# Token loop of a fused tokeniser, attention and feed-forward kernel: layer 1 of all quarters as whole fp32 matmuls, in rearranged PSUM banks

### Which function is being tuned?

```python
def _layer(x, A, W, b, g, be, m, v, relu):
    x = einsum('btvc,co->btvo', x, W)
    x = einsum('uv,btvo->btuo', A, x) + b
    x = (x - m) * (g * rsqrt(v + EPS)) + be
    return relu(x) if relu else x

h = mean_over_nodes(_layer(_layer(_layer(x, A, W0, ...), A, W1, ...), A, W2, ..., relu=False))
h = concatenate([h, txt], axis=1)
h = h + attention(layernorm(h))          # one head, D = 64
h = h + feed_forward(layernorm(h))       # 30 steps: tanh, sigmoid gate, layernorm, 64x64 matmul
```

### What does the change do?

Layer 1 takes one fp32 matmul for every quarter; the fp16 parts of z1 and of W1, and the matmuls and the VectorE and ScalarE instructions that made and used them, are gone. The z1 fp32 copy now has all four quarters. Layer 1 of pair 0 writes into banks 4 and 5, from which mix of pair 1 has been evicted; layer 1 of pair 1 keeps banks 6 and 7. Layer 0 is in the order pair 0, pair 1, with pair 0 at the start of a step and pair 1 after both mixes. ScalarE evicts the second half of y0 first and the fp32 copy last, and takes both evictions of mix in a row. For pair 1 GpSimd only halves, and VectorE sums 38 nodes instead of 19, in a reduction of its own; for pair 0 it sums 19. The waits follow. The diff, without signatures and semaphore declarations:

```diff
-                nc.scalar.activation(W1hi[:], w1[:], ACT.Identity, scale=sc[:, 7:8]).then_inc(hi_made, 1)
...
-                dve.wait_ge(hi_made, 2)
-                v_.scalar_tensor_tensor(W1lo[:], w1[:], sc[:, 7:8], W1hi[:], ALU.mult, ALU.subtract)
                 v_.tensor_scalar(W1s[:], w1[:], sc[:, 7:8], None, ALU.mult)
...
-        z1hi = sb("z1hi", [P, 2, PAIRS, GV], F16)
-        z1lo = sb("z1lo", [P, 2, PAIRS, GV], F16)
-        z1f = sb("z1_whole", [P, 2, PAIRS, GV])
+        z1f = sb("z1_whole", [P, 2, QUART, GV])
         y1 = sb("y1", [P, 2, QUART, GF, V])
...
-        pooled = sem("pooled")
-
-        Y0B, Z1B, Y1B = 0, 2, 6
+        pooled = [sem("pooled_first"), sem("pooled_second")]
+
+        Y0B, Z1B = 0, 2
+        Y1B = ((4, 5), (6, 7))
...
                 def mix(it, par, p):
 
-                    n = pair_unit(it, p)
-                    pe.wait_ge(y0lo_by_pool, y0_unit(it, p) + 1)
-                    pe.wait_ge(y0lo_by_dve, y0_unit(it, p) + 1)
-                    if late(n, 2):
-                        pe.wait_ge(z1lo_done, n - 1)
-                        pe.wait_ge(z1f_done, n - 1)
+                    n = unit(it, p)
+                    pe.wait_ge(y0lo_by_pool, n + 1)
+                    pe.wait_ge(y0lo_by_dve, n + 1)
+                    if late(it, 1):
+                        if p == 0:
+                            pe.wait_ge(z1f_done, it * QUART - 2)
+                        else:
+                            for i in range(2):
+                                pe.wait_ge(y1_done[i], unit(it - 1, 0) + 1)
                     for t in range(CHUNKS):
                         f0, w = SPAN[t]
                         for y, a in ((y0hi, AThi), (y0hi, ATlo), (y0lo, AThi)):
@@ -585,30 +576,27 @@
 
                 def layer1(it, par, p):
 
-                    n = pair_unit(it, p)
-                    pe.wait_ge(z1lo_done, n + 1)
-                    if late(n, 1):
-                        pe.wait_ge(y1_done[0], n)
-                    o = ps[:, Y1B, 0:GV]
-                    nc.tensor.matmul(o, W1hi[:], z1hi[:, par, p, :], start=True, stop=False)
-                    nc.tensor.matmul(o, W1hi[:], z1lo[:, par, p, :], start=False, stop=False)
-                    nc.tensor.matmul(o, W1lo[:], z1hi[:, par, p, :], start=False, stop=True).then_inc(y1_ready[0], 1)
-                    pe.wait_ge(z1f_done, n + 1)
-                    if late(n, 1):
-                        pe.wait_ge(y1_done[1], n)
-                    nc.tensor.matmul(ps[:, Y1B + 1, 0:GV], W1s[:], z1f[:, par, p, :], start=True, stop=True).then_inc(y1_ready[1], 1)
-
+                    for i in range(2):
+                        if p == 0:
+                            pe.wait_ge(z1f_done, it * QUART + 3 + i)
+                        else:
+                            pe.wait_ge(z1f_done, it * QUART + 3 + i)
+                            if late(it, 1):
+                                pe.wait_ge(y1_done[i], unit(it, p) - 1)
+                        nc.tensor.matmul(ps[:, Y1B[p][i], 0:GV], W1s[:], z1f[:, par, 2 * p + i, :],
+                                         start=True, stop=True).then_inc(y1_ready[i], 1)
+
+                layer0(0, 0, 0, 1)
                 layer0(0, 0, 1, 1)
-                layer0(0, 0, 0, 1)
 
                 def body(it, par, pair, last=False):
 
                     if not last:
-                        layer0(it + 1, 1 - par, 1, pair + 2)
+                        layer0(it + 1, 1 - par, 0, pair + 2)
                     mix(it, par, 0)
                     mix(it, par, 1)
                     if not last:
-                        layer0(it + 1, 1 - par, 0, pair + 2)
+                        layer0(it + 1, 1 - par, 1, pair + 2)
                     if late(it, 1):
                         layer1(it - 1, 1 - par, 1)
                     layer1(it, par, 0)
@@ -618,57 +606,59 @@
             @block.scalar
             def _(act):
                 def y0_high(it, par, p):
-                    act.wait_ge(y0_ready, y0_unit(it, p) + 1)
+                    act.wait_ge(y0_ready, unit(it, p) + 1)
                     if late(it, 1):
-                        act.wait_ge(y0lo_by_pool, y0_unit(it, p) - 1)
+                        act.wait_ge(y0lo_by_pool, unit(it, p) - 1)
+                    nc.scalar.activation(y0hi[:, par, p, HC:2 * HC], ps[:, Y0B + 1, 0:HC], ACT.Relu).then_inc(y0hi_done, 1)
                     nc.scalar.activation(y0hi[:, par, p, 0:HC], ps[:, Y0B, 0:HC], ACT.Relu).then_inc(y0hi_done, 1)
                     nc.scalar.activation(y0f[:, p, :], ps[:, Y0B, 0:HC], ACT.Relu).then_inc(y0f_done, 1)
-                    nc.scalar.activation(y0hi[:, par, p, HC:2 * HC], ps[:, Y0B + 1, 0:HC], ACT.Relu).then_inc(y0hi_done, 1)
 
                 def z1_high(it, par, p):
-                    act.wait_ge(z1_ready, pair_unit(it, p) + 1)
-                    nc.scalar.activation(z1hi[:, par, p, :], ps[:, Z1B + 2 * p, 0:GV], ACT.Identity).then_inc(z1hi_done, 1)
-                    nc.scalar.activation(z1f[:, par, p, :], ps[:, Z1B + 2 * p + 1, 0:GV], ACT.Identity).then_inc(z1f_done, 1)
-
+                    act.wait_ge(z1_ready, unit(it, p) + 1)
+                    for i in range(2):
+                        nc.scalar.activation(z1f[:, par, 2 * p + i, :], ps[:, Z1B + 2 * p + i, 0:GV],
+                                             ACT.Identity).then_inc(z1f_done, 1)
+
+                y0_high(0, 0, 0)
                 y0_high(0, 0, 1)
-                y0_high(0, 0, 0)
 
                 def body(it, par, pair, last=False):
                     if not last:
+                        y0_high(it + 1, 1 - par, 0)
+                    z1_high(it, par, 0)
+                    z1_high(it, par, 1)
+                    if not last:
                         y0_high(it + 1, 1 - par, 1)
-                    z1_high(it, par, 0)
-                    if not last:
-                        y0_high(it + 1, 1 - par, 0)
-                    z1_high(it, par, 1)
                 steps(act, body)
 
             @block.gpsimd
             def _(pool):
                 def y0_low(it, par, p):
-                    pool.wait_ge(y0f_done, y0_unit(it, p) + 1)
+                    pool.wait_ge(y0f_done, unit(it, p) + 1)
                     nc.gpsimd.tensor_tensor(y0lo[:, par, p, 0:HC], y0f[:, p, :], y0hi[:, par, p, 0:HC],
                                             ALU.subtract).then_inc(y0lo_by_pool, 1)
 
                 def halve(it, par, p):
 
-                    n = pair_unit(it, p)
+                    n = unit(it, p)
                     pool.wait_ge(y1_done[0], n + 1)
                     pool.wait_ge(y1_done[1], n + 1)
                     y = y1[:, par, 2 * p:2 * p + 2].rearrange("p q f v -> p (q f) v")
                     nc.gpsimd.tensor_tensor(y[:, :, U1:2 * U1], y[:, :, U1:2 * U1], y[:, :, 0:U1], ALU.add).then_inc(halved, 1)
-                    pool.wait_ge(halved, n + 1)
-                    nc.gpsimd.tensor_tensor(y[:, :, U2:V], y[:, :, U2:V], y[:, :, U1:U2], ALU.add).then_inc(quartered, 1)
-
+                    if p == 0:
+                        pool.wait_ge(halved, n + 1)
+                        nc.gpsimd.tensor_tensor(y[:, :, U2:V], y[:, :, U2:V], y[:, :, U1:U2], ALU.add).then_inc(quartered, 1)
+
+                y0_low(0, 0, 0)
                 y0_low(0, 0, 1)
-                y0_low(0, 0, 0)
 
                 def body(it, par, pair, last=False):
                     if not last:
-                        y0_low(it + 1, 1 - par, 1)
+                        y0_low(it + 1, 1 - par, 0)
                     if late(it, 1):
                         halve(it - 1, 1 - par, 0)
                     if not last:
-                        y0_low(it + 1, 1 - par, 0)
+                        y0_low(it + 1, 1 - par, 1)
                     if late(it, 1):
                         halve(it - 1, 1 - par, 1)
                 steps(pool, body)
@@ -678,52 +668,53 @@
             @block.vector
             def _(dve):
                 def y0_low(it, par, p):
-                    dve.wait_ge(y0hi_done, y0_unit(it, p) * 2 + 2)
+                    dve.wait_ge(y0hi_done, unit(it, p) * 2 + 1)
                     nc.vector.scalar_tensor_tensor(y0lo[:, par, p, HC:2 * HC], ps[:, Y0B + 1, 0:HC], 0.0,
                                                    y0hi[:, par, p, HC:2 * HC], ALU.max, ALU.subtract).then_inc(y0lo_by_dve, 1)
 
-                def z1_low(it, par, p):
-                    dve.wait_ge(z1hi_done, pair_unit(it, p) + 1)
-                    nc.vector.tensor_tensor(z1lo[:, par, p, :], ps[:, Z1B + 2 * p, 0:GV],
-                                            z1hi[:, par, p, :], ALU.subtract).then_inc(z1lo_done, 1)
-
                 def weigh(it, par, p, i):
 
-                    dve.wait_ge(y1_ready[i], pair_unit(it, p) + 1)
-                    nc.vector.scalar_tensor_tensor(y1[:, par, 2 * p + i].rearrange("p f v -> p (f v)"), ps[:, Y1B + i, 0:GV],
+                    if late(it, 2):
```

(61 more changed lines are left out.)

### What does the profiler show before the change?

The page is one execution under the profiler, slowest core; times in us unless marked ns, Lnnn a source line. Parts: engine busy times, 40 slices in busy tenths (PEclk is TensorE's granted clock), DMA queues, the critical chain, the costliest instruction groups (busy, mean ns, idle before and its releaser), DMA issues. The chain is left out here.

```text
span 1687.8 us, 64798 instructions
## 1 busy us (share of the span) xinstructions
PE 1570.6 (93%) x22603; PEld 1125.7 (67%) x22603; DVE 1408.3 (83%) x3354; ACT 1170.3 (69%) x2706; POOL 1348.5 (80%) x1500
## 2 busy tenths in 40 slices
PE   8599999999999999999999999999858699999999
PEld 8466666666666666666666666666557588888887
DVE  6388888888888888888888888888767899999998
ACT  3377777777777777777777777777525688888886
POOL 2388888888888888888888888888727788888887
PEclk9999999999999999999999999999979799999999
DMA  5200000000000000000000000000102000000001
GB/s 116 87 7 7 6 7 7 6 7 6 7 6 7 7 6 7 6 7 7 7 7 6 7 6 7 7 6 7 19 5 57 17 0 0 0 0 0 0 0 38
DMA packets 21670, 21.66 MB, mean 13 GB/s; under 512 B 12254, under 2 KB 19342, under 8 KB 21271
## 3 DMA queue, kind: packets, MB, share of 16 engines
q1 hardware_dynamic: 18554, 19.07, 4.3%
q0 software_dynamic: 1120, 1.44, 0.3%
q10 hardware_dynamic: 1972, 0.86, 0.3%
HBM read 14.43 MB, written 6.92 MB: 13 GB/s over the span
## 5 line engine op out<-in xcount | busy, mean ns | idle before, releaser
L693 DVE SCALAR_TENSOR_TENSOR y<-ps,negb,abar 128x375 f32<-128x375 f32 x820 | 477.4, 603 | 129.6 <-PE ps L595 125.2
L649 POOL TENSOR_TENSOR y0lo<-y_whole,y0hi 128x384 f16<-128x384 f32 x410 | 375.0, 915 | 146.1 <-ACT y_whole L625 132.4
L580 PE MATMUL ps<-AThi,y0hi 64*128 64x150 f16 (+1 forms) x4920 | 435.9, 217 | 6.4 <-POOL y0lo L649 4.0
L580 PE MATMUL ps<-AThi,y0lo 64*128 64x150 f16 (+1 forms) x4920 | 436.5, 215 | 0.0
L580 PE MATMUL ps<-ATlo,y0hi 64*128 64x150 f16 (+1 forms) x4920 | 436.2, 215 | 0.0
L624 ACT ACTIVATE y0hi<-ps 128x384 f16<-128x384 f32 x410 | 201.7, 492 | 328.9 <-PE ps L563 324.5
L658 POOL TENSOR_TENSOR y<-y 128x370 f32<-128x370 f32 x410 | 398.1, 971 | 8.3 <-DVE y L693 1.8
L1281 POOL TENSOR_TENSOR rs<-var,expo 128x8 f32<-128x8 f32 x180 | 313.9, 1754 | 50.7 <-DVE var L1348 50.7
L599 PE MATMUL ps<-z_whole,W1s 128*128 128x375 f32 x820 | 340.7, 497 | 0.1
L682 DVE SCALAR_TENSOR_TENSOR y0lo<-ps,y0hi 128x384 f16<-128x384 f32 x410 | 226.5, 553 | 75.2 <-ACT y0hi L626 75.2
L580 PEld LDWEIGHTS ps<-AThi,y0hi 64*128 64x128 f16 x4920 | 259.2, 94 | 21.6 <-issue 11.6
(11 more groups left out here) (199 smaller groups left out, 2413.6 us busy)
## 6 DMA issues: line engine op xcount, KB each, us to landing
z_static<-z_rows SPq DMA_DIRECT2D x410, 18.0 KB
xs<-in_x_v SPq DMA_DIRECT2D x5, 720.7 KB, 9.1
z_rows<-zp SPq DMA_DIRECT2D x10, 240.0 KB
h_rows<-h SPq DMA_DIRECT2D x16, 96.0 KB, 1.9
h2r<-h_rows SPq DMA_DIRECT2D x6, 256.0 KB, 2.7
out<-h2r SPq DMA_DIRECT2D x6, 256.0 KB, 2.3
z_rows<-zp POOLq DMA_DIRECT2D x5, 240.0 KB, 3.5
h<-in_txt SPq DMA_DIRECT2D x1, 512.0 KB, 4.9
```

The costliest lines, as they stand in the source:

```text
L580: last = nc.tensor.matmul(ps[:, Z1B + 2 * p + j, f0 * V:f0 * V + w], y[rows, par, p, t * C:(t + 1) * C], a[rows, BAND0[t]:BAND0[t] + w], s ...
L649: nc.gpsimd.tensor_tensor(y0lo[:, par, p, 0:HC], y0f[:, p, :], y0hi[:, par, p, 0:HC], ALU.subtract).then_inc(y0lo_by_pool, 1)
L693: nc.vector.scalar_tensor_tensor(y1[:, par, 2 * p + i].rearrange("p f v -> p (f v)"), ps[:, Y1B + i, 0:GV], negb1[:, 0:1], abar[:].rearran ...
```

### How long did it take before?

| what | value |
|---|---|
| median of 3 runs | 1688.97 us |
| profiled execution, its own time | 1689.59 us |
| its span | 1687.8 us |
| TensorE matmul busy, whole span | 1570.6 us (93%) |
| VectorE / ScalarE / GpSimd busy, whole span | 1408.3 / 1170.3 / 1348.5 us |
| from 200 to 1200 us (inside the loop): TensorE, VectorE, ScalarE, GpSimd busy | 963.9, 836.0, 722.5, 853.2 us |
| granted TensorE clock there | 1.00 of full speed |
| groups of the loop in those 1000 us | 180 |

### What happened to the run time?

New time over old: 0.9554, so faster.

| kernel | median, us | ratio to before (95% interval) |
|---|---|---|
| before | 1689.49 (1688.37 to 1690.54, 4 runs) | 1 |
| after | 1613.92 (1611.89 to 1616.42, 4 runs) | 0.9554 (0.9537 to 0.957) |

The change takes 75.6 us off, 4.5%. The forecast was 1640 us with a range from 1620 to 1667, so the direction was right and the gain was half as large again as forecast.

What follows compares the result with a forecast made beforehand. TensorE was taken to bound the loop by work and bank waits; a step of 2.68 + 2.5 + about 0.12, or 5.3 us instead of 5.56, over 205 steps gives 53 us, taken as 49: 1640 us, between 1620 and 1667.

Steps and rivals of the forecast that it cites:

- TensorE bounds the loop, in part by its own work and in part by waiting for banks 6 and 7: Token loop: TensorE sets the 5.56 us step, with its own work plus waits for banks 6 and 7 in layer 1.
- Layer 0 and the mixes fill the first 2.68 us and stay as they are: First stretch of a step, layer 0 and both mixes: 2.68 us of 5.56 us, unchanged by the change.
- four fp32 matmuls are 2.4 to 2.6 us: Layer 1 after the change: four fp32 matmuls at 0.6 to 0.65 us each hold TensorE for 2.4 to 2.6 us.
- about 0.12 us of gaps: Whole step after the change: about 0.12 us for the remaining gaps, added to 2.68 and 2.5 us.
- 0.7 us of its layer-1 stretch for waiting: Layer 1 before the change: of 2.88 us, 2.2 us is work and 0.7 us waiting for banks 6 and 7.
- the 4 us that I had taken off for hand-overs: Whole loop: 0.26 us a step over 205 steps gives 53 us, taken as 49 because some hand-over will cost.
- Every input comes 0.3 us or more ahead of its use, the last weighing of pair 0 is the tightest: Layer 1 inputs and evicted banks: ready 0.3 us or more early; tightest is pair 0's last weighing before pair 1's next mix.
- The way to the other side: Layer 1: fp32 matmuls do not overlap, 0.79 us each, step 5.84 us, kernel 1746 us; slower by over 0.2% had chance 0.07.

### Why was the prediction wrong?

The main cause of the gain of 75.6 us is that TensorE no longer waits in the token loop: a step takes 5.19 us instead of 5.56, over 205 steps. Of the 0.37 us, 0.22 come from the stretch with layer 0 and the mixes and 0.15 from layer 1. It is not a gain in arithmetic. Whole fp32 layer 1 alone, put into the kernel before, made it slower (1736.8 us, ratio 1.027); and with two quarters put back into fp16 parts, all banks and orders of the changed kernel kept, it took 1566.2 us, 48 us less than the changed kernel.

- "TensorE bounds the loop, in part by its own work and in part by waiting for banks 6 and 7": right as far as it goes; TensorE also waited for bank 1. With layer 1 of both pairs put back into banks 6 and 7, the changed kernel took 1775.3 us, 161 us more than the changed kernel, and its layer-1 stretch 3.48 us instead of 2.73.
- **"Layer 0 and the mixes fill the first 2.68 us and stay as they are": this step failed.** The stretch fell to 2.46 us, 0.22 us a step or 45 us in all, for which the forecast had nothing. Its instructions are the same; what went was waiting, which the profile does not note as idle time, since the modelled ends of the matmuls cover it. I had taken the distance between two starts for work because no idle time stood beside it.
- What it waited for: in the kernel before, the second layer 0 of a step needs bank 1, which VectorE empties (low part of y0) only after ScalarE's third eviction: the low part ended at 809.95 and layer 0 started at 810.05, 0.21 us later than the mixes had let it. The eviction order alone, put into the kernel before, gave 0.3%, because the same low part then stood behind a node sum that waited 0.22 us for GpSimd. With both orders put right it gave 1.6% (28.6 us). With the eviction order alone undone, the changed kernel lost 65 us. The change did both: it evicts the second half first and puts the low part ahead of the sum. In the whole loop, this wait is about 0.13 us of the 0.22 us a step (the mean distance between the two starts of layer 0 fell from 2.41 to 2.29 us with both orders put right, and to 2.20 us in the changed kernel).
- The rest of this stretch, about 0.09 us a step as a mean: in every second step the first mix came 0.35 to 0.39 us behind layer 0 and not 0.18. With four steps in a pass of the hardware loop this came in every fourth step and no longer in every second (44 of 176), so it goes with the jump back. In the changed kernel it came in none of 180 steps. The likely reason is that nothing holds TensorE's instruction stream up there: in the changed kernel TensorE's compare-and-branch at the end of a pass (0.215 us in the trace) ends 1.56 us ahead of the next layer 0, in the kernel before only 0.44 to 0.48 us ahead. That is not the whole of it. With the eviction order alone undone the branch ended 1.62 us ahead, and in every second step the first mix was still 0.15 to 0.20 us late. There layer 0 starts 0.23 us behind VectorE's low part (803.92 and 804.15), so the stream was probably held up at that wait in place of the branch. No run tested either reading.
- The forecast for layer 1, "four fp32 matmuls are 2.4 to 2.6 us" plus "about 0.12 us of gaps": the first holds, 8 instructions at 0.315 us are 2.52 us; the gaps are 0.21 us, about 0.10 at the change from fp16 to fp32 and as much at the change back. Layer 1 took 2.73 us where 2.62 were forecast, an error of 23 us the other way, which hid half of the first one. These two gaps were in the kernel before already: the forecast took 0.7 us of its layer-1 stretch for waiting, but by the starts there I estimate about 0.48 us of waiting for banks 6 and 7 (0.33 and 0.15), and the rest went at the changes between fp16 and fp32.
- The two errors together: forecast 5.30 us a step, measured 5.19. In total 0.11 x 205 = 23 us, and most of the rest of the distance to 1640 us (26 us) is the 4 us that I had taken off for hand-overs. So the forecast was saved from a larger miss by an error of its own, which is luck.
- "Every input comes 0.3 us or more ahead of its use, the last weighing of pair 0 is the tightest": right in the step that was looked at. In the changed kernel those weighings end at 804.61 and mix of pair 1 starts at 804.96. With two quarters in fp16 parts they end at 808.67 and TensorE waits.
- The way to the other side, fp32 matmuls that do not overlap and hold TensorE for 0.79 us each, did not happen: eight instructions took 2.79 us in all.
- The order of the pairs in layer 0, which the forecast counted on without pricing it, is worth 38 us (1651.9 us with it undone: mix of pair 0 then starts 0.34 us behind layer 0, behind GpSimd's low part). The split of the node sums is worth nothing (1615.95 us with it undone, ratio 0.9553 against 0.9554).

The single undone parts (161, 65, 38 and 0 us; by the ratios, each to before on its own chip, 158, 63, 37 and 0) do not add up to the gain. They need not, if an undone order brings back a wait that also delays others; that is an argument, and no run took two of them back together.

### What carries over to other kernels?

Where one engine should set the pace, measure its stretches from start to start against the same instructions elsewhere in the trace (here 2.20 us against 2.41 from one layer 0 to the next): pipelined matmuls hide a wait of 0.2 us in their modelled ends. A buffer is released by the last reader in another engine's program order, so when one order is changed, look at what stands ahead of the releasing instruction there; here evicting the second half first only moved the wait and gave 0.3%, and the low part put ahead of the sum made it 1.6%. And once the waits are gone, ask again whether the part that was made dearer to get there is still needed: two quarters back in fp16 parts gave another 3%.

### What was not expected of the hardware?

- TensorE's first mix came 0.04 to 0.23 us late once in each pass of the hardware loop in kernels where TensorE also waited elsewhere in the step, and in no step of the three kernels where it did not (the changed kernel, the same with the node sums as before, and the same with one quarter in fp16 parts; 0.18 us behind layer 0 in all of 539 steps). The Trainium skill, page "Advanced Engine Details and Errata", section "Control Flow Timing", gives about 108 ns for a compare-and-branch; in these traces TensorE's took 207 to 215 ns, twice that, and those of the other engines 45 to 56 ns, half of it; the measurement decides.
- Where fp32 matmuls follow fp16 ones of layer 0 in the changed kernel, the first takes 0.42 us until the next starts and the others 0.315. Its weight load takes 189 ns, against 96 to 98 ns in fp16, and starts with it. The Trainium skill, page "TensorE: Matmul & The Clock Gate", section "Weight-path perf modes — Fast Weight Load (FWL) and DoubleRow", says that the fast load applies to 128 weights in types other than fp32; the two durations agree with that. In the kernel before, the fp32 load ran beside the fp16 matmuls of 375 columns, and the first fp32 instruction took 0.32 us until the next.
